# Fused attention and feed-forward kernel: four shared PSUM banks, two pairs of score banks, written-out opening and closing

### What is the reference?

```python
q = ln @ Wq                                   # ln: layernorm of x; 8 heads of 64
k, v = split(concat([xn, ln]) @ Wkv)          # xn: layernorm of ctx, so 512 keys
sim = (q / scale) @ k.T
out = softmax(sim - max(sim)) @ v @ Wout
x = x + tanh(g_xattn) * out
h = bit_linear(layernorm(x), w1)              # 512 -> 2048, rows rounded to 8 bits, ternary weights
h = silu(depthwise_conv1d(h, conv_w, conv_b)) # three taps along the tokens
x = x + tanh(g_ffn) * bit_linear(h, w2)       # 2048 -> 512
```

### What does the change do?

The ring `gen` has four banks, P V takes its place in that ring and loses its own bank, and the scores have two pairs of banks. Which bank a use gets is its place in a written list of all uses. Only `f1` units 0 and 4 stay in PSUM; units 2 and 6 take the stored form. All engines get an opening (up to five batches), a steady step for t from 5 to 31, and a closing, each with its own order. The small vectors are loaded as rows and turned by TensorE. Each half of the output has a semaphore of its own. In the opening ScalarE issues its weight loads after the first normalisation, and the transposes of the feed-forward weights stand between other work.

```diff
-GEN = 5
-SIMS = 1
-LAST = B + 5
+GEN = 4
+SIMS = 2
+STEADY = 5
...
-        pv_ps = pb("pv_ps", [P, 512])
...
+        STEADY_USES = [
+            (4, "f1", 3), (2, "k", 3), (3, "pv", 2), (3, "pv", 3), (1, "xT", 0), (5, "f2", 0), (4, "f1", 4),
+            (4, "f1", 5), (5, "f2", 1), (4, "f1", 6), (1, "xT", 1), (4, "f1", 7), (3, "wo", 0), (1, "v", 0),
+            (1, "v", 1), (3, "wo", 1), (1, "k", 0), (2, "pv", 0), (1, "q", 0), (0, "ctxT", 0), (4, "amax", 0),
+            (1, "q", 1), (4, "s2", 0), (2, "pv", 1), (1, "k", 1), (0, "ctxT", 1), (1, "v", 2), (3, "d1", 0),
+            (3, "f1", 0), (1, "k", 2), (3, "f1", 1), (1, "v", 3), (3, "f1", 2), (0, "pad", 0), (0, "pad", 1),
+            (0, "pad", 2),
+        ]
...
+        def bank(b, use, part):
+            return gen[:, NTH[b, use, part] % GEN, :]
...
-        AJ, PJ = (0, 2, 4, 6), (1, 3, 5, 7)
+        AJ, PJ = (0, 4), (1, 2, 3, 5, 6, 7)
...
-                with nc.allow_non_contiguous_dma(reason="small vectors, once"):
-                    for i, vec in enumerate((gm, bm, gl, bl)):
-                        sp.dma_start(affine[:, i, :], vec.rearrange("(c p) -> p c", p=P)).then_inc(sig.consts_loaded, 16)
...
+                for i, vec in enumerate((gm, bm, gl, bl)):
+                    sp.dma_start(crows[0:DT, i * P:(i + 1) * P], vec.rearrange("(c p) -> c p", p=P)).then_inc(sig.consts_loaded, 16)
+                sp.dma_start(crows[0:CT, 4 * P:5 * P], conv_b.rearrange("(c p) -> c p", p=P)).then_inc(sig.consts_loaded, 16)
+                sp.dma_start(crows[0:CT, 5 * P:8 * P], conv_w.rearrange("(c p) a k -> c (p a k)", p=P)).then_inc(sig.consts_loaded, 16)
...
+            def opening():
+                load_x(0); load_projection(0); load_ctx(0); constants(); load_projection(1); load_projection(2); load_ctx(1)
...
+            def small_vectors():
+                pe.wait_ge(sig.consts_loaded, 8 * 16)
+                ps = sim_ps[:, 0, 0, :]
+                for i in range(4):
+                    nc.tensor.transpose(ps[:, i * DT:(i + 1) * DT], crows[0:DT, i * P:(i + 1) * P], identf[0:DT, 0:DT])
...
+            def opening():
+                small_vectors(); ctxT(0, 0); ctxT(0, 1); xT(0, 0); xT(0, 1); v(0, 0); q(0, 0); k(0, 0); sim(0, 0); sim(0, 1)
...
+            def step(t, par):
+                f1(t - 4, 3); k(t - 2, 3); pv(t - 3, 2, 1 - par); pv(t - 3, 3, 1 - par); xT(t - 1, 0); f2(t - 5, 0, 0)
+                f2(t - 5, 0, 1); f1(t - 4, 4); f2(t - 5, 0, 2); f1(t - 4, 5); f2(t - 5, 0, 3); f2(t - 5, 1, 0)
+                f2(t - 5, 1, 1); f2(t - 5, 1, 2); f2(t - 5, 1, 3); sim(t - 2, 4); sim(t - 2, 5); f1(t - 4, 6); xT(t - 1, 1)
+                f1(t - 4, 7); wo(t - 3, 0); v(t - 1, 0); v(t - 1, 1); wo(t - 3, 1); k(t - 1, 0); pv(t - 2, 0, par)
+                q(t - 1, 0); ctxT(t, 0); sim(t - 2, 6); sim(t - 2, 7); amax(t - 4); q(t - 1, 1); second_scales(t - 4)
+                pv(t - 2, 1, par); k(t - 1, 1); sim(t - 1, 0); ctxT(t, 1); v(t - 1, 2); sim(t - 1, 1); first_units(t - 3)
+                f1(t - 3, 0); k(t - 1, 2); f1(t - 3, 1); v(t - 1, 3); f1(t - 3, 2); sim(t - 1, 2); sim(t - 1, 3)
...
+            def opening():
+                x_norm(0); projection_hi(0); load_w2(); ctx_norm(0); load_w1b(); projection_hi(1); kv_affine(0, 0)
```

More of the change, by code:

```diff
@@ L284, in build @@
[L284 to L292, removed]
-        def bank_free(b, use, part):
[L296 to L307, removed]
-                n -= GEN
@@ L310, in iterations @@
[L310 to L313 removed]
+        READERS = {
+            ("f1", 3): (sig.u_ready, FCH, 4), ("k", 3): (sig.k_lo, DT, 4), ("pv", 2): (sig.oT_lo, PAIRS, 3),
+            ("pv", 3): (sig.oT_lo, PAIRS, 4), ("xT", 0): (sig.zT_ready, 8, 6), ("f2", 0): (sig.out_ready, TT, 1),
+            ("f1", 4): (sig.conv_ready, CT, 10), ("f1", 5): (sig.u_ready, FCH, 6), ("f2", 1): (sig.out_ready, TT, 2),
+            ("f1", 6): (sig.u_ready, FCH, 7), ("xT", 1): (sig.zT_ready, 8, 8), ("f1", 7): (sig.u_ready, FCH, 8),
+            ("wo", 0): (sig.x1_ready, TT, 1), ("v", 0): (sig.v_lo, KT, 1), ("v", 1): (sig.v_lo, KT, 2),
+            ("wo", 1): (sig.x1_ready, TT, 2), ("k", 0): (sig.k_lo, DT, 1), ("pv", 0): (sig.oT_lo, PAIRS, 1),
+            ("q", 0): (sig.q_lo, 2, 1), ("ctxT", 0): (sig.zT_ready, 8, 2), ("amax", 0): (sig.am2_ready, 1, 1),
+            ("q", 1): (sig.q_lo, 2, 2), ("s2", 0): (sig.sc2_ready, 1, 1), ("pv", 1): (sig.oT_lo, PAIRS, 2),
+            ("k", 1): (sig.k_lo, DT, 2), ("ctxT", 1): (sig.zT_ready, 8, 4), ("v", 2): (sig.v_lo, KT, 3),
+            ("d1", 0): (sig.dq1_ready, 1, 1), ("f1", 0): (sig.conv_ready, CT, 2), ("k", 2): (sig.k_lo, DT, 3),
+            ("f1", 1): (sig.u_ready, FCH, 2), ("v", 3): (sig.v_lo, KT, 4), ("f1", 2): (sig.u_ready, FCH, 3),
+            ("wT", 0): (sig.wT_ready, 0, 1), ("wT", 1): (sig.wT_ready, 0, 2), ("wT", 2): (sig.wT_ready, 0, 3),
+            ("wT", 3): (sig.wT_ready, 0, 4), ("wT", 4): (sig.wT_ready, 0, 5), ("wT", 5): (sig.wT_ready, 0, 6),
+            ("wT", 6): (sig.wT_ready, 0, 7), ("wT", 7): (sig.wT_ready, 0, 8), ("wT", 8): (sig.wT_ready, 0, 9),
+            ("wT", 9): (sig.wT_ready, 0, 10), ("wT", 10): (sig.wT_ready, 0, 11), ("wT", 11): (sig.wT_ready, 0, 12),
+            ("wT", 12): (sig.wT_ready, 0, 13), ("wT", 13): (sig.wT_ready, 0, 14), ("wT", 14): (sig.wT_ready, 0, 15),
+            ("wT", 15): (sig.wT_ready, 0, 16), ("wT", 16): (sig.wT_ready, 0, 17), ("wT", 17): (sig.wT_ready, 0, 18),
+            ("wT", 18): (sig.wT_ready, 0, 19), ("wT", 19): (sig.wT_ready, 0, 20), ("wT", 20): (sig.wT_ready, 0, 21),
+            ("wT", 21): (sig.wT_ready, 0, 22), ("wT", 22): (sig.wT_ready, 0, 23), ("wT", 23): (sig.wT_ready, 0, 24),
+            ("wT", 24): (sig.wT_ready, 0, 25), ("wT", 25): (sig.wT_ready, 0, 26), ("wT", 26): (sig.wT_ready, 0, 27),
+            ("wT", 27): (sig.wT_ready, 0, 28), ("wT", 28): (sig.wT_ready, 0, 29), ("wT", 29): (sig.wT_ready, 0, 30),
+            ("wT", 30): (sig.wT_ready, 0, 31), ("wT", 31): (sig.wT_ready, 0, 32), ("mean", 0): (sig.wmean_ready, 0, 1),
+            ("mean", 1): (sig.wmean_ready, 0, 2),
+        }
@@ new lines, in build @@
+        OPENING_USES = [
[17 rows of a table added]
+        ]
+        STEADY_USES = [
[5 rows of a table added]
+            (0, "pad", 2),
+        ]
+        CLOSING_USES = [
[12 rows of a table added]
+        ]
+        ORDER = OPENING_USES + [(t - lag, use, part) for t in range(STEADY, B) for lag, use, part in STEADY_USES] + CLOSING_USES
+        NTH = {use: n for n, use in enumerate(ORDER) if use[1] != "pad"}
+        def bank(b, use, part):
+            return gen[:, NTH[b, use, part] % GEN, :]
+        def bank_free(b, use, part):
+            n = NTH[b, use, part] - GEN
+            while n >= 0 and ORDER[n][1] == "pad":
+                n -= GEN
+            if n < 0:
+                return None
+            b, use, part = ORDER[n]
+            reader, per_batch, count = READERS[use, part]
+            return reader, per_batch * b + count
@@ L411, in store @@
             def store(b, j, k):
-                if j == 0 and due(b):
-                    sp.wait_ge(sig.out_stored, 16 * TT * b)
+                if due(b):
+                    sp.wait_ge(sig.out_stored[j], 16 * b)
                     sp.sem_inc(sig.passed, 1)
@@ L466, in _ @@
+            opening()
+            for t in range(STEADY, B):
+                step(t, t % 2)
+            closing()
+            sp.wait_ge(sig.out_stored[0], 16 * B)
+            sp.wait_ge(sig.out_stored[1], 16 * B)
         @block.tensor
@@ L475, in split @@
                 return mm
+            def small_vectors():
[3 more added lines that the diff above has]
+                    nc.tensor.transpose(ps[:, i * DT:(i + 1) * DT], crows[0:DT, i * P:(i + 1) * P], identf[0:DT, 0:DT])
+                nc.tensor.transpose(ps[:, 4 * DT:4 * DT + CT], crows[0:CT, 4 * P:5 * P], identf[0:CT, 0:CT])
+                for k in range(3):
+                    nc.tensor.transpose(ps[:, (2 + k) * CT:(3 + k) * CT], crows[0:CT, 5 * P + k:8 * P:3], identf[0:CT, 0:CT])
+                nc.tensor.matmul(ps[:, 5 * CT:5 * CT + 2], ones[0:1, :], crows[0:1, 8 * P:8 * P + 2], start=True, stop=True) \
+                    .then_inc(sig.consts_psum, 1)
@@ L477, in mean @@
             def mean(i):
+                if free := bank_free(0, "mean", i):
+                    pe.wait_ge(*free)
+                ps = bank(0, "mean", i)[:, 0:1]
                 pe.wait_ge(sig.wabs_ready, 2 * i + 2)
-                if i:
-                    pe.wait_ge(sig.wmean_ready, i)
                 for part in range(2):
-                    mm = nc.tensor.matmul(pv_ps[:, S + i:S + i + 1], ones[:, :], wsum[:, 2 * i + part:2 * i + part + 1],
+                    mm = nc.tensor.matmul(ps, ones[:, :], wsum[:, 2 * i + part:2 * i + part + 1],
@@ L484, in mean @@
                                           start=(part == 0), stop=(part == 1))
                 mm.then_inc(sig.wsum_psum, 1)
[L487 to L510, removed]
```

(98 more changed lines are left out.)

728 lines of the change are left out of this document (239 added, 489 removed), and 29 rows, old and new, of tables (CLOSING_USES, OPENING_USES).

### Where does the old version spend its time?

The page is one execution under the profiler, slowest core; times in us unless marked ns, Lnnn a source line. Parts: engine busy times, 40 slices in busy tenths (PEclk is TensorE's granted clock), DMA queues, the critical chain, the costliest instruction groups (busy, mean ns, idle before and its releaser), DMA issues. The chain is left out here.

```text
span 2109.7 us, 42478 instructions
## 1 busy us (share of the span) xinstructions
PE 1976.9 (94%) x13834; PEld 1116.6 (53%) x13896; DVE 1967.1 (93%) x3603; ACT 1757.1 (83%) x3498; POOL 972.2 (46%) x1000
## 2 busy tenths in 40 slices
PE   0989999999999999999999999999999999999865
PEld 0455555555555555555555555555555555555432
DVE  2598999999999999999999999999999999999987
ACT  2957998988998889889998988998889889998741
POOL 2322544455445445554544455445445554544343
PEclk9999999999999999999999999999999999999977
DMA  6336555565656455556455564655555556554530
GB/s 229 95 66 128 98 104 105 103 121 101 121 108 111 100 107 110 111 114 121 101 106 103 103 121 101 124 114 105 98 112 107 114 107 121 103 107 83 100 65 20
DMA packets 621752, 225.13 MB, mean 107 GB/s; under 512 B 584672, under 2 KB 584672, under 8 KB 621024
## 3 DMA queue, kind: packets, MB, share of 16 engines
q1 hardware_dynamic: 618928, 214.04, 52.1%
q10 hardware_dynamic: 2608, 8.39, 1.1%
HBM read 62.96 MB, written 16.78 MB: 38 GB/s over the span
## 5 line engine op out<-in xcount | busy, mean ns | idle before, releaser
L789 ACT ACTIVATE probs<-sim_ps,nmax 128x512 f32<-128x512 f32 x512 | 349.0, 691 | 150.3 <-DVE nmax L1110 115.4
L1463 POOL TENSOR_TENSOR p_split<-probs,p_split 128x1024 f16<-128x1024 f32 x96 | 212.8, 2217 | 357.7 <-ACT p_split L813 319.9
L1450 POOL TENSOR_TENSOR late<-late,sc 128x1024 f32<-128x1024 f32 x128 | 321.1, 2530 | 101.2 <-ACT sc L881 101.2
L1110 DVE TENSOR_REDUCE nmax<-sim_ps 128x2 f32<-128x1024 f32 x256 | 310.8, 1214 | 17.9 <-PE sim_ps L521 15.4
L635 PE MATMUL gen<-xqT,wT 128*128 128x256 bf16 x2048 | 264.7, 276 | 12.8 <-DVE late L1220 8.4
L1433 POOL TENSOR_SCALAR late<-late,cw,cb 128x256 f32<-128x256 f32 x256 | 155.1, 614 | 231.9 <-issue 216.7
L644 PE MATMUL gen<-wT,late 128*128 128x512 bf16 x962 | 243.0, 385 | 11.3 <-DVE late L1180 7.7
L635 PEld LDWEIGHTS gen<-xqT,wT 128*128 128x128 bf16 x2048 | 191.9, 99 | 94.9 <-issue 54.6
L1125 DVE SCALAR_TENSOR_TENSOR p_split<-probs,rinv,p_split 128x512 f16<-128x512 f32 x320 | 224.2, 740 | 5.4 <-ACT p_split L801 5.1
L801 ACT ACTIVATE p_split<-probs,rinv 128x512 f16<-128x512 f32 x320 | 212.2, 714 | 6.3 <-DVE rinv L1117 6.3
L472 PE MATMUL gen<-wkv_h,kvT_h 128*128 128x512 f16 x512 | 195.9, 383 | 2.3 <-DVE wT L1080 2.3
(11 more groups left out here) (135 smaller groups left out, 5057.2 us busy)
## 6 DMA issues: line engine op xcount, KB each, us to landing
cin<-in_ctx SPq DMA_DIRECT2D x32, 512.0 KB, 4.5
xin<-in_x SPq DMA_DIRECT2D x32, 512.0 KB, 4.3
late<-in_x SPq DMA_DIRECT2D x32, 512.0 KB, 4.4
out<-late SPq DMA_DIRECT2D x64, 256.0 KB, 2.1
pT<-p_split SPq DMA_TRANSPOSE x512, 3.3
late<-in_L_ffn_w ACTq DMA_DIRECT2D x1, 4096.0 KB, 18.0
wT<-in_L_xattn_Wkv SPq DMA_DIRECT2D x1, 2048.0 KB, 16.3
late<-in_L_ffn_w ACTq DMA_DIRECT2D x1, 2048.0 KB, 10.6
```

What stands on the lines that cost most here:

```text
L789: nc.scalar.activation(probs[:, s % 2, h, :], sim_ps[:, s % SIMS, h, :], ACT.Exp, bias=nmax[:, s % 2, h:h + 1], scale=1.0, accum_out=psums ...
L1110: nc.vector.tensor_reduce(nmax[:, s % 2, :], sim_ps[:, s % SIMS, :, :], AX.X, ALU.max, negate=True).then_inc(sig.max_ready, 1)
L1450: nc.gpsimd.tensor_tensor(silus(i), silus(i), rows(), ALU.mult) \
L1463: nc.gpsimd.tensor_tensor(p_split[:, s % 2, 1, :], probs[:, s % 2, :, :].rearrange("p h n -> p (h n)"), p_split[:, s % 2, 0, :], ALU.subtr ...
```

### How long did it take before?

| what | before |
|---|---|
| time, median of 3 runs | 2110.54 us (2107.98 to 2111.94) |
| profiled execution, its own time | 2111.52 us |
| its span | 2109.7 us |
| TensorE busy | 1976.9 us (94%) |
| VectorE busy | 1967.1 us (93%) |
| ScalarE busy | 1757.1 us (83%) |
| GpSimd busy | 972.2 us (46%) |
| mean granted TensorE clock | 0.982 of full speed |

### Faster or slower?

The edit cost 1.8% of the run time.

| what | before | after |
|---|---|---|
| time, median of 3 runs | 2110.54 us | 2147.99 us (2147.83 to 2148.68) |
| ratio, 95% interval | | 1.018 (1.0157 to 1.0203) |
| span of the profiled execution | 2109.7 us | 2146.0 us |
| TensorE busy | 1976.9 us | 1971.0 us |
| VectorE busy | 1967.1 us | 2037.6 us |

The kernel became 37 us slower. TensorE's mean granted clock was the same, 0.982 of full speed before and 0.983 after. The windows of the kernel after answer to the earlier trace rows; the columns are the same.

A forecast was written before the change was run, and what follows sets the result against it. The prediction took VectorE to bound the kernel's long middle and expected only its idle time to move: 2110.5 - 25 (opening) - 4 (closing) - 4 (middle) = 2077.5 us. It predicted 2078 us, range 2044 to 2118.

The forecast's parts named there:

- The time is VectorE's work plus its idle time: Whole kernel: time is VectorE's work, 1967.1 us, plus idle time of 80 us before 250, 44 in the middle, 19 after 2050.
- The change leaves VectorE's work as it is: VectorE, whole kernel: work unchanged, since convolution units 2 and 6 in the stored form stay near 2.57 us each.
- The opening, 25 us: First 250 us: earlier x and key-value weights, vectors as rows and batch 1's work take 25 of 80 us idle off.
- the closing, 4 us: End of the kernel: the serial end stays, but batches 30 and 31 interleave better, saving 4 us.
- the middle's idle time, 4 us less: Middle: two score-bank pairs cut waits, while four banks leave each use 7.3 us instead of 10; net 4 of 44 off.
- The strongest way to a slower end is the ring: Steady batches: late banks stop TensorE, then VectorE, 1.5 us more in each of 27, losing 40 us; end near 2122 us.
- VectorE bounds the kernel, with TensorE close behind: Long middle stretch: VectorE, 1755.8 us busy of 1800, sets the pace, with TensorE at 1763.6 close behind.

### Why was the prediction wrong?

**The cause.** The change made the kernel 37 us slower because in it VectorE instructions of a kind that GpSimd can hold fall beside GpSimd's 2.4 us scalings of the hidden rows: a held instruction stands still until the GpSimd instruction ends, and the profile counts that as busy. The time lost beside these scalings was about 12 us in the kernel before and about 139 us after. VectorE's busy time grew by 70.5 us (1967.1 to 2037.6) with the same work. The largest parts are the small vector d1, two numbers a partition, with 56.6 us (0.21 to 1.98 us each), the splits of the probabilities into high and low parts with 46.4, the cast from int16 to bfloat16 with 13.8 and the outer taps of the convolution with 9.1, less 48.8 us in two groups of instructions that were held more before. That these holds carry the loss was shown by making d1 on ScalarE and leaving the rest of the change as it is: the changed kernel then took 2059.8 us, 88 us less, with VectorE busy for 1943.2 us, and the probability splits were hardly held either; the same edit in the kernel before, where d1 isn't held, gave 3.4 us. Two things stay open. No run freed all the held instructions, so what is left to gain from them isn't known. And it is argued from the timelines, not shown, that the new order as a whole brings the two engines' instructions together: putting only the two layers' small row scales (d1 belongs to the first) back in their old order freed d1, but the cast was held in its place, and the kernel gained 4 us.

**"The time is VectorE's work plus its idle time."** As a sum this holds for any engine and says nothing of which one sets the pace, but it is what made the miss readable. The span grew by 36.3 us: 70.5 more work, 34.2 less idle time.

**"The change leaves VectorE's work as it is."** This step failed. I costed the instructions one by one from their mean durations and found the new form of the convolution units no dearer. That was nearly so (product 0.68 us, as before; taps 0.48 instead of 0.47, as some of them were held too). But the durations that I read for the kernel before belonged to its order. The trace of the kernel before already showed that they depend on it: a small instruction on two elements took 1.13 us there and its neighbour 0.21, and the rounding of the hidden rows took 1.01 us on the mean with a shortest of 0.68. I read these as the price of the instruction, not as a wait inside it, and so the forecast had no term for a change in such waits. The term put at nothing measured 70.5 us.

**The opening, 25 us; the closing, 4 us; the middle's idle time, 4 us less.** The idle time fell by 33.1 us in the first 250 us and by 3.9 us in the last stretch, and rose by 2.5 us in the middle. Over the whole span that is 34.2 us less against the 33 forecast. The size is close, but the middle's term had the wrong sign and the opening's made up for it. The wait of 31.8 us for the small vectors went; how much of that is due to loading them as rows and how much to what no longer stands ahead of them, no run separates.

**"The strongest way to a slower end is the ring", 2122 us.** The direction came true, but not by the ring. In the changed kernel, with four banks, VectorE's idle time in the middle is 46.7 us against 44.2, and with the same ring, but d1 made on ScalarE, it ran 51 us faster than the kernel before. A ring does cost much when the order isn't made for it: with four banks under its own order, the kernel before took 2564.4 us, and VectorE's idle time, not its busy time, showed the loss.

**"VectorE bounds the kernel, with TensorE close behind."** By busy time it was the other way round: TensorE was busy for 1763.6 us of the middle's 1800, VectorE for 1755.8. Over 20 batches of the kernel before TensorE is 99.5% busy (1208.4 us of 1215.0), so a quicker VectorE could have given little there, and making d1 on ScalarE gave that kernel only 3.4 us. After the change TensorE fell to 95% (1207.3 us of 1270.3), and the longest of its waits in the middle, 37.6 us in all, is for VectorE's query splits: a VectorE made slower by 2.6 us a batch did set the pace.

### What carries over to other kernels?

Where VectorE is near its limit and GpSimd works beside it, read each VectorE group's shortest duration beside its mean. Where all instructions of the group are of one form, a mean well above the shortest can be a wait that the profile counts as work, and a new order can double it or remove it. Moving one held instruction off the engine, even one that alone takes 0.2 us, can give back many times its own length (here VectorE's busy time fell by 94.4 us for 6.7 us of work); but check which instruction stands next, because a hold that is only pushed along (to the cast, or to the next long GpSimd instruction) gives nothing. Keep long two-input GpSimd instructions away from VectorE's scalings from SBUF to SBUF, its casts and its two-input SBUF operations, and let its reductions, reciprocals and reads from PSUM run beside them.

### What did the runs show of the hardware?

- A very small VectorE instruction is held as well: d1, on two elements a partition, took up to 2.33 us beside a GpSimd instruction of 2.4 us, against 0.21 us alone.
- Which forms: the float32 scalings from SBUF to SBUF, the cast from int16 to bfloat16 (0.42 us alone, up to 2.48 in the changed kernel with the two layers' row scales in their old order), and the two-input operations from SBUF (the probability split, 0.74 alone, up to 2.91) were lengthened. In the changed kernel reciprocals (0.17 us), maxima over SBUF and PSUM (2.28 and 1.21 us), the batch-norm statistics (0.67 us) and operations with one input in PSUM (0.67 us) kept their duration when they began inside the same GpSimd instructions.
- Four GpSimd multiplications of 256 elements took 4 x 0.81 = 3.2 us on the mean, against 2.47 us for one of 1024.
